# One gather for the embedding and LoRA rows, and the first normalization moved from DVE to ACT

## What was changed

The host lays the two tables side by side (256 + 8 columns), and one indirect DMA per tile fetches 264 values per token in place of two that fetch 8 and 256. The LoRA transposes wait for that gather. DVE ends the normalization with the product of minus the mean and the reciprocal deviation, and ACT applies scale and bias; ACT does it for group g + 2 between copy_qk(g, 2) and copy_qk(g, 3).

```diff
-        staged = [sb1(f"staged{n}", [P, TILES, C]) for n in range(2)]
-        staged_a = [sb1(f"staged_a{n}", [P, TILES, RANK]) for n in range(2)]
+        staged = [sb1(f"staged{n}", [P, TILES, C + RANK]) for n in range(2)]
...
-            if dst is None:
-                ins = nc.vector.scalar_tensor_tensor(lnt[:, 4, :], mvt[:, :, 0], -1.0, lnt[:, 2, :], ALU.mult, ALU.mult)
-            else:
-                for i in range(TILES):
-                    ins = nc.vector.tensor_scalar(dst[:, i, :], src[:, i, :], mvt[:, i, 0:1], lnt[:, 2, i:i + 1],
-                                                  ALU.subtract, ALU.mult)
-            link_last = ins
-            link_last.then_inc(done, 1)
+            nc.vector.scalar_tensor_tensor(lnt[:, 4, :], mvt[:, :, 0], -1.0, lnt[:, 2, :], ALU.mult, ALU.mult).then_inc(done, 1)
...
-                for dst, table, done in ((staged_a, lora_a, gathered_a), (staged, tok_w, gathered)):
-                    for i in range(TILES):
-                        off = bass.IndirectOffsetOnAxis(ap=idx_g[par][:, i:i + 1].bitcast(U32), axis=0)
-                        pool.indirect_dma_start(dst[par][:, i, :], None, table, off).then_inc(done[par], 16)
+                for i in range(TILES):
+                    off = bass.IndirectOffsetOnAxis(ap=idx_g[par][:, i:i + 1].bitcast(U32), axis=0)
+                    pool.indirect_dma_start(staged[par][:, i, :], None, table, off).then_inc(gathered[par], 16)
...
+            def normal1(g, par):
+                act.wait_ge(norm1, g + 1)
+                need(act, x_transposed, g)
+                for i in range(TILES):
+                    ins = nc.scalar.activation(xn[:, i, :], h_new[par][:, i, :], ACT.Identity, bias=ln[:, 4, i:i + 1],
+                                               scale=ln[:, 2, i:i + 1])
+                ins.then_inc(xn_ready, 1)
...
             def first1():
                 copy_at(0)
                 root1(0)
+                normal1(0, 0)
                 copy_at(1)
                 round_xt(0, 0)
                 root1(1)
+                normal1(1, 1)
...
                 copy_qk(g, 2)
+                if not beyond(g + 2):
+                    normal1(g + 2, par)
                 copy_qk(g, 3)
...
-                        staged[par][:, 2 * m:2 * m + 2, :], ALU.mult, ALU.add)
+                        staged[par][:, 2 * m:2 * m + 2, 0:C], ALU.mult, ALU.add)
...
-                need(dve, x_transposed, g)
-                layer_norm(dve, g, h_new[par], stats, mv, ln, xn, var_ready, std_ready, xn_ready, dve_chain,
+                need(dve, xn_ready, g)
+                layer_norm(dve, g, h_new[par], stats, mv, ln, None, var_ready, std_ready, norm1, dve_chain,
...
-                pe.wait_ge(gathered_a[par], 16 * TILES * (half + 1))
+                pe.wait_ge(gathered[par], 16 * TILES * (half + 1))
...
-                    ins = nc.tensor.transpose(ps[0:RANK, 0, i * P:(i + 1) * P], staged_a[par][:, i, :], ident[:])
+                    ins = nc.tensor.transpose(ps[0:RANK, 0, i * P:(i + 1) * P], staged[par][:, i, C:C + RANK], ident[:])
...
-        "tok_w": L0_tok_weight,
-        "lora_a": L0_tok_lora_A,
+        "table": np.concatenate([np.asarray(L0_tok_weight), np.asarray(L0_tok_lora_A)], axis=1),
```

More of the change, by code:

```diff
@@ L113, in phases, with tower_kernel @@
     epilogue(G - 1, G // 2 - 1, 1)
-def tower_kernel(nc, idx, tok_w, lora_a, lora_b, wattn, battn, vbias, wproj, bproj, embk_rev, embv_pad,
+def tower_kernel(nc, idx, table, lora_b, wattn, battn, vbias, wproj, bproj, embk_rev, embv_pad,
                  w_in, b_in, w_out, leaf, ident_in, tree_in, out):
@@ L169, in tower_kernel @@
         w_loaded = sem("w_loaded")
-        gathered, gathered_a = two("gathered"), two("gathered_a")
+        gathered = two("gathered")
         a_transposed, at_copied, lora_ready, h_made = (sem(n) for n in ("a_transposed", "at_copied", "lora_ready", "h_made"))
@@ L175, in tower_kernel @@
         h_stored, v_stored, parts_stored = two("h_stored"), two("v_stored"), [sem(f"parts_stored{n}") for n in range(4)]
-        dve_chain, ek_chain = sem("dve_chain"), sem("ek_chain")
+        dve_chain, ek_chain, norm1 = sem("dve_chain"), sem("ek_chain"), sem("norm1")
         wa = sb1("wa", [P, CM, 3 * C])
@@ L186, in tower_kernel @@
         mv = sb1("mv", [P, TILES, 2])
-        ln = sb1("ln", [P, 4, TILES])
+        ln = sb1("ln", [P, 5, TILES])
         xn = sb1("xn", [P, TILES, C])
```

## The program it belongs to

```python
def _layernorm(x, axis=-1, eps=1e-05):
    m = jnp.mean(x, axis=axis, keepdims=True)
    v = jnp.var(x, axis=axis, keepdims=True)
    return (x - m) / jnp.sqrt(v + eps)

# weight: 50257 x 256, lora_A: 50257 x 8, lora_B: 8 x 256, all float32
base_out = weight[x]
lora_out = jnp.einsum('bsr,rd->bsd', lora_A[x], lora_B)
h = base_out + lora_out * SCALING
h = h + attention(_layernorm(h, axis=-1))      # begins with qkv = x @ Wattn + battn
h = h + trees(_layernorm(h, axis=-1))
```

## The kernel as it stood

| | before |
|---|---|
| median of 3 runs | 1132.11 us (1128.95 to 1136.58) |
| the profiled execution's own time | 1123.55 us |
| its span | 1121.7 us |
| PE / DVE / ACT / POOL busy in the span | 87% / 67% / 59% / 28% |
| 110 to 120 us: PE / DVE / ACT / POOL busy | 8.99 / 9.43 / 6.91 / 3.38 of 10 us |
| first to last gather of the embedding stage | 3.88 to 104.16 us |

### Its profile

One profiled execution on the slowest core, in us unless ns is written; L12 is line 12 of the kernel. 1 busy time (PEld: TensorE's weight loads), 2 busy tenths in 40 slices (PEclk: granted clock), 3 DMA queues, 4 the chain that ended last, 5 costly groups with the idle time before them and its releaser, 6 DMA issues. The chain is left out here.

```text
span 1121.7 us, 28488 instructions
## 1 busy us (share of the span) xinstructions
PE 977.6 (87%) x10976; PEld 854.7 (76%) x11008; DVE 748.7 (67%) x1516; ACT 663.6 (59%) x1768; POOL 311.2 (28%) x336
## 2 busy tenths in 40 slices
PE   2987988999989998899998998877889888988987
PEld 1776787798878988889887887765677777767876
DVE  3797855677556775657656576575677686776757
ACT  1465777777566775767767656643445463454534
POOL 6775000021112210221112221270415143250423
PEclk9999979999999999999999999988999898998989
DMA  5497691644446435455364263450535243351423
GB/s 183 119 249 234 202 254 30 138 82 119 110 86 142 97 103 126 87 123 111 87 145 87 67 177 113 77 171 17 152 93 152 61 127 113 90 164 48 147 74 115
DMA packets 105953, 136.62 MB, mean 122 GB/s; under 512 B 11608, under 2 KB 89840, under 8 KB 105712
## 3 DMA queue, kind: packets, MB, share of 16 engines
q0 software_dynamic: 20736, 63.21, 23.7%
q1 hardware_dynamic: 85104, 71.84, 23.1%
HBM read 97.18 MB, written 37.75 MB: 120 GB/s over the span
## 5 line engine op out<-in xcount | busy, mean ns | idle before, releaser
L805 ACT ACTIVATE probs<-ps,neg_max 128x128 f32<-128x128 f32 (+1 forms) x512 | 236.0, 530 | 34.4 <-DVE neg_max L1055 33.1
L1055 DVE TENSOR_REDUCE neg_max<-ps 128x2 f32<-128x512 f32 (+1 forms) x192 | 133.0, 693 | 120.3 <-PE ps L1396 119.4
L659 POOL DMA_INDIRECT leaf_rows<-leaf,leaf_at x128 | 128.3, 1003 | 215.1 <-DVE leaf_at L1195 180.8
L1592 PE MATMUL ps<-wo_hi,m_hi 128*128 128x256 f32 x384 | 120.9, 315 | 16.8 <-DVE m_lo L1181 16.8
L1364 PE MATMUL ps<-q_stack,r_stack 97*128 97x64 bf16 x1536 | 117.6, 234 | 19.3 <-ACT att_b L817 9.1
L908 ACT ACTIVATE acts<-ps,small 128x512 f32<-128x512 f32 x96 | 64.9, 676 | 108.7 <-remote 56.8
L805 ACT ACTIVATION_READ_ACCUMULATOR probs<-ps,neg_max 128x1 f32 x512 | 129.1, 260 | 0.0
L1406 PE MATMUL ps<-ident,probs 128*128 128x128 f32 x768 | 120.4, 280 | 2.1 <-ACT probs L805 2.1
L1364 PEld LDWEIGHTS ps<-q_stack,r_stack 97*128 97x128 bf16 x1536 | 98.6, 112 | 27.6 <-ACT att_b L817 17.3
L1592 PE MATMUL ps<-wo_lo,m_hi 128*128 128x256 f32 x384 | 116.1, 302 | 0.0
L1592 PE MATMUL ps<-wo_hi,m_lo 128*128 128x256 f32 x384 | 115.8, 301 | 0.0
(11 more groups left out here) (135 smaller groups left out, 2131.1 us busy)
## 6 DMA issues: line engine op xcount, KB each, us to landing
qk_d<-parts SPq DMA_DIRECT2D x32, 384.0 KB, 3.5
q_stack<-qk_d SPq DMA_DIRECT2D x48, 256.0 KB, 5.7
k_stack<-qk_d SPq DMA_DIRECT2D x192, 64.0 KB, 2.8
k_stack<-qk_d SPq DMA_DIRECT2D x48, 128.0 KB, 4.7
h_d<-h_new SPq DMA_DIRECT2D x8, 512.0 KB, 3.6
v_d<-v_out SPq DMA_DIRECT2D x8, 512.0 KB, 4.9
v_in<-v_d SPq DMA_DIRECT2D x8, 512.0 KB, 5.8
y_d<-y1s POOLq DMA_DIRECT2D x32, 128.0 KB, 4.0
```

The lines of the kernel that those rows point to most:

```text
L659: pool.indirect_dma_start(leaf_rows[r][:, i, :], None, leaf, off).then_inc(leaf_loaded[r], 16)
L805: ins = nc.scalar.activation(pr[:, cols], sc[:, cols], ACT.Exp, bias=neg_max[:, x:x + 1], accum_out=sums[par][:, x // XB, x % XB:x % XB + 1])
L1055: nc.vector.tensor_reduce(neg_max[:, s * XP[par]:(s + 1) * XP[par]], ps[:, 2 + s % 2, :].rearrange("p (x s) -> p x s", x=XP[par]), AX.X, A ...
L1592: ins = nc.tensor.matmul(ps[:, 6 + i // 2, (i % 2) * C:(i % 2 + 1) * C], a[p % 2][m][:, i * P:(i + 1) * P], b[:, tile(p, m), :], start=(p ...
```

## A guess before measuring

The prediction took the exchange between DVE and ACT to bound the embedding stage, an eighth of the span. Its terms gave 1132 + 8 - 2 = 1138 us; it predicted 1137 us, range 1128 to 1146.

## Timing with the edit

The kernel now needs 0.93% more time.

| | before | after |
|---|---|---|
| median of 11 runs | 1130.02 us (1122.27 to 1136.58) | 1141.14 us (1135.19 to 1145.03) |
| ratio | | 1.0093, 95% interval 1.0065 to 1.0120 |
| the profiled execution's own time | 1123.55 us | 1135.19 us |
| its span | 1121.7 us | 1133.4 us |
| 110 to 120 us: PE / DVE / ACT / POOL busy | 8.99 / 9.43 / 6.91 / 3.38 of 10 us | 9.72 / 7.65 / 4.86 / 3.52 of 10 us |

The kernel is 0.93% slower, 11 us. The last line tells where: DVE's eighth and last xt_lo, which ends the front of the embedding stage, starts 14.95 us later. Everything behind it is the same program in both kernels. From that instant to the end of the span the execution before took 993.8 us and the one after 990.6 us. In all the executions profiled for this study that length lies between 988.0 and 1003.5 us, so single spans say little to within several microseconds.

The account below looks back on a forecast made before the run.

Parts of the forecast that it names:

- its sum: Whole kernel: 1132 us, plus 8 us for six longer groups, less 2 us hidden by the stores' stall, 1138 us.
- The most likely outcome, within 1%: Whole kernel: time within 1% of before, chance 0.78; faster by over 1% 0.06, slower by over 1% 0.16.
- The gather is on no waiting path after the start: Embedding stage: TensorE waits for rows twice, 16.8 us, 15.2 at first fill; halving POOL's issues buys almost nothing.
- The 1.3 us saved on DVE is lost in the wait, and the group becomes 1.3 us longer: Six repeated embedding groups: DVE waits for copy_qk 3 from 78.0 until 80.60 us; 6 x 1.3 = 8 us.
- But the place matters: ACT in each group: normalizing between copy_qk 2 and copy_qk 3 moves copy_qk 3's end from 78.60 to about 80.60 us.
- the forecast's slow case: Nothing hidden: 8 us for groups, 3 for first wide rows, 1 for first two normalizations, 12 us, to 1144; chance 0.16.
- The stall on the stores hides perhaps 2 us: Embedding stage, near 82 to 87 us: the stall on the parts' stores hides perhaps 2 of the 8 us added.

## Review

### Why the prediction was right in direction and range, and short by half

The forecast was 1137 us, slower by 5 us than the 1132 it started from (its sum gives 1138); the kernel became 11 us slower, 1141.14 against 1130.02 us. The main cause is the normalization on ACT: with that half of the change alone the ratio is 1.0108 (1.0069 to 1.0147), with the gather alone 0.9991 (0.9972 to 1.0011). The most likely outcome, within 1%, came true narrowly, at 0.93% with an interval that reaches 1.20%. Two costs were left out of the sum and a saving in it was too small; the range was wide enough to hold that.

- "The gather is on no waiting path after the start": right. TensorE waits for rows only at the first fill, 15.9 us in place of 15.2. The forecast allowed 0 to 3 us of cost at the start; with the gather alone the end of the stage's front (DVE's last xt_lo, the low part of the normalized rows) came 1.3 us later in the trace.
- "The 1.3 us saved on DVE is lost in the wait, and the group becomes 1.3 us longer": right in mechanism and size where the clock holds. The forecast had DVE wait 2.6 us for copy_qk 3, ACT's copy of the group's last q and k block, which comes behind the normalization; the trace shows 2.41 us. With matmuls put into TensorE's idle stretch, so that its clock stayed at full rate, the groups took 15.0 us against 13.7. With only one of four tiles normalized on ACT the wait fell by the 1.46 us of work left out, and the group took 13.5 us.
- "But the place matters": the forecast put the cost down to the normalization standing between copy_qk 2 and copy_qk 3. The place is not the whole of it. Moved one step later, behind copy_qk 3, the same work made the kernel 1152.31 us, ratio 1.0210. DVE's wait moved to the next two results that it needs from ACT, and TensorE got xn still later. At either place DVE waits for what ACT does next. The 1.5 us that DVE gave up was work in a stretch where both engines take turns, and ACT needs 2.06 us for it.
- The Trainium skill, "ScalarE: Activation LUTs", section "Rules for kernel authors", budgets about 0.3 us for an activation with its bias as a pointer and about 0.83 ns per element; by that the estimate for 256 elements is 0.51 us. The trace is near it: 2.06 us for four in a row, 0.515 us each, and 0.60 us for one alone.
- What the sum left out, first: TensorE's clock. xn comes later, so TensorE stands idle 2.35 to 2.79 us ahead of the transposes of five groups, where before it was 0.9 to 1.2 us in most, and then runs for 3 to 4 us, once for about 10 us, at a granted clock near 0.5. The first q block comes late, ACT copies it late, and DVE waits for it ahead of its first subtraction from it, the first rest (1.50 and 1.11 us where it was 0.54) and then for the LoRA product (0.45 and 0.72 us where it was nothing). That is 16.5 us per group where the exchange alone gives 15.0. Filling the idle stretch brought the ratio from 1.0093 to 1.0041, about 6 of the 11 us, with intervals that just touch; in the stage of the profiled executions it gave back 4.1 of 15 us, with one slow stretch left. So the clock is between a quarter and about half of the loss by these two measures.
- The Trainium skill, "TensorE: Matmul & The Clock Gate", section "HAM oscillation — how this bites in real kernels", describes this form: a wait between two bursts of matmuls throttles the clock again, and the next burst begins slow. The trace agrees in form, with the granted clock at 0.57 behind the idle stretch near 121 us, but not in length: the waits of the page's example are about 3 to 5 us, the idle stretches here 2.35 to 2.79 us. Here the measurement decides.
- The idle row ahead of the transposes, and what the change would add to it, could have named the clock as a rival. It could not have settled it, since the trace before also has an idle stretch of 2.38 us behind which the clock stayed at full rate.
- What the sum left out, second: the start. The normalizations of the first two groups (1 us) and the wide rows (3 us) stood in the forecast's slow case and at nothing in its sum. DVE's second xt_lo, behind which the repeated order of six groups begins, came 3.5 us later than before. With the normalization alone it came 1.7 us later, with the gather alone 1.4 us.
- "The stall on the stores hides perhaps 2 us": right in direction, and too small. In the one group where ACT must wait for earlier stores to end, this wait fell by 3.7 us, from 5.3 to 1.6 us, and the group took 17.0 us in place of 19.05, each in a single execution. The waits of ACT (total us, times, longest us), before and after:

```profile
ACT x L749 <- DMA qk_d<-parts: 5.3, 1, 5.3
```

```profile
ACT x L748 <- DMA qk_d<-parts: 1.6, 1, 1.6
```

Not settled is why the later stages of single executions differ by up to 15.5 us (988.0 to 1003.5 us from the last xt_lo to the end). They run the same instructions, and no experiment was made on it.

### What to carry to other kernels

Work moved off the busiest engine pays only if the engine that takes it has idle time at that point of the order; here ACT was busy 6.91 of 10 us, but more than half of its idle time lay ahead of the statistics, and behind them 2.06 us more of its work made DVE wait 2.41 us for ACT's next copy. Before moving a step that TensorE waits for, look at the idle row ahead of TensorE's next work: lengthening it can lower the clock and cost as much again as the delay itself (here 1.5 us per group beside 1.3). And halving an engine's instructions is worth nothing where nobody waits for that engine: with one gather in place of two, and nothing else changed, the ratio was 0.9991.

### What the runs showed of the hardware that was not expected

Idle time ahead does not settle alone whether TensorE's granted clock falls. In the kernel before, TensorE stood idle for 2.38 us and the clock stayed at full rate, in the timeline and the view by stretches:

```profile
97.28 1.09 PE L1298 MATMUL ps<-ident,xn 128*128 128x128 f32 x8 [2.38 <-DVE xn L228]
```

```profile
96.00:98.00 2.00, 0.72 (x7) 1.00 0.42 98
98.00:100.00 2.00, 2.00 (x14) 1.00 0.52 148
```

The reverse occurs too. In the changed kernel the clock also fell near 131 to 134 us, some 8 us behind the idle stretch, with TensorE at work; that group took 16.5 us as well. With one of four tiles normalized on ACT, the clock was at half in two stretches of about 3.5 us, near 61 to 64.5 and 75 to 78 us, with TensorE at work all along; the groups there still took 13.45 and 13.55 us, as if the clock had held. That suggests that a low granted clock costs time only where something waits for the slow work; no experiment was made on it.
